# The last expert layer of a vision tower: router logits from fp32 products of tile pairs, and finished expert rows scattered to the result

**Profiler page.** One profiled execution on the slowest core, in us unless ns is written; L12 is line 12 of the kernel. 1 busy time (PEld: TensorE's weight loads), 2 busy tenths in 40 slices (PEclk: granted clock), 3 DMA queues, 4 the chain that ended last, 5 costly groups with the idle time before them and its releaser, 6 DMA issues.

```text
span 3040.5 us, 50387 instructions
## 1 busy us (share of the span) xinstructions
PE 2413.6 (79%) x19148; PEld 1172.2 (39%) x19151; DVE 1972.1 (65%) x3649; ACT 1441.3 (47%) x2768; POOL 350.0 (12%) x358
## 2 busy tenths in 40 slices
PE   4269999999999669999999999997799975650440
PEld 1034444444444334444444444436344432230330
DVE  7547655656655586899979888623777778852124
ACT  3154555555555534677765777643344432130110
POOL 5400000000000030000000000000610001405336
PEclk9659999999999857999987999865899996855675
DMA  1300000000000000000000000000000000000313
GB/s 56 98 1 1 1 1 1 1 1 1 1 1 1 1 34 1 2 2 2 2 2 2 2 2 2 2 1 1 1 1 1 1 28 0 0 0 11 54 36 46
DMA packets 49561, 30.46 MB, mean 10 GB/s; under 512 B 43886, under 2 KB 45596, under 8 KB 48956
## 3 DMA queue, kind: packets, MB, share of 16 engines
q1 hardware_dynamic: 44332, 21.05, 2.7%
q0 software_dynamic: 5008, 6.40, 1.1%
HBM read 16.25 MB, written 12.13 MB: 9 GB/s over the span
## 4 chain that ended last, share of the span: by engine, by line
PE 67%; DVE 13%; POOL 7%; issue 6%; ACT 5%; DMA 1%; SPq 1%; POOLq 0%; DVEq 0%; ACTq 0%; PEldq 0%
PE PS L2020 9%; PE PS L696 9%; PE PS L1998 8%; PE PS L2008 8%; PE PS L660 7%; PE PS L679 5%; PE PS L1118 3%; DVE A L890 3%; PE PS L1091 3%; POOL A L2141 2%; ACT A L806 2%; PE PS L1096 2%; POOL XN L1749 2%; POOL expert_rows L1743 2%; PE PS L682 2%
## 5 line engine op out<-in xcount | busy, mean ns | idle before, releaser
L890 DVE TENSOR_REDUCE A<-PS 128x2 f32<-128x512 f32 (+1 forms) x1156 | 720.0, 669 | 178.5 <-PE PS L682 83.7
L806 ACT ACTIVATE A<-PS 128x512 f32<-128x512 f32 (+1 forms) x1220 | 598.4, 545 | 265.4 <-PE PS L660 167.3
L2326 DVE TENSOR_REDUCE A<-PS 128x1 f32<-128x384 f32 x726 | 398.7, 555 | 277.8 <-PE PS L2008 250.8
L2123 ACT ACTIVATE A<-PS,A 128x384 f32<-128x384 f32 x726 | 415.8, 581 | 327.7 <-PE PS L1998 296.1
L679 PE MATMUL PS<-A 48*128 48x256 f16 (+1 forms) x2312 | 459.7, 291 | 19.2 <-DVE A L890 15.6
L660 PE MATMUL PS<-A 50*128 50x256 f16 (+2 forms) x2440 | 444.1, 272 | 34.3 <-ACT A L806 31.6
L2008 PE MATMUL PS<-A 128*128 128x384 f16 x1452 | 355.1, 329 | 1.4 <-ACT A L353 0.7
L1998 PE MATMUL PS<-A 128*128 128x384 f16 x1452 | 353.4, 328 | 0.2
L696 PE MATMUL PS<-A 128*17 128x256 f32 (+2 forms) x4880 | 311.1, 374 | 0.0
L2020 PE MATMUL PS<-A,XN 128*64 128x384 f32 x1452 | 285.3, 500 | 0.0
L660 PEld LDWEIGHTS PS<-A 50*128 50x128 f16 x2440 | 192.8, 98 | 225.3 <-ACT A L806 165.2
(11 more groups left out here) (370 smaller groups left out, 2619.7 us busy)
## 6 DMA issues: line engine op xcount, KB each, us to landing
expert_rows<-zeros POOLq DMA_DIRECT2D x1, 3072.0 KB, 15.6
A<-expert_rows SPq DMA_DIRECT2D x4, 768.0 KB, 9.2
expert_outputs<-A SPq DMA_DIRECT2D x8, 320.0 KB
tokens_scratch<-A SPq DMA_DIRECT2D x1, 2048.0 KB, 6.7
A<-A SPq DMA_DIRECT2D x128, 1.0 KB
H<-tokens_scratch SPq DMA_DIRECT2D x2, 992.0 KB
A<-in_xpad SPq DMA_DIRECT2D x1, 1584.0 KB, 9.3
A<-in_f_w SPq DMA_DIRECT2D x2, 704.0 KB, 4.9
```

The source lines that it names most:

```text
L806: nc.scalar.activation(PB[:, t % SLOTS, 2 * y:2 * y + 2, lo:hi], s_[:, :, lo:hi], ACT.Exp, scale=1.0 / SS).then_inc(b_ex, 1)
L890: nc.vector.tensor_reduce(MXB[:, m % 2, k:k + 2, kb], s_[:, :, 0:w], AX.X, ALU.max).then_inc(b_s1f, 1)
L2123: nc.scalar.activation(PT[:, n % PTS, :], PS[:, n % 3, 0:GW], ACT.Exp, scale=msc[:, 3:4]).then_inc(a_ex, 1)
L2326: nc.vector.tensor_reduce(MX[:, gi % 2, u, jj:jj + 1], PS[:, 3 + n % 3, 0:GW], AX.X, ALU.max).then_inc(a_s1f, 1)
```

**Starting point.**

| what | us |
|---|---|
| median of 3 runs | 3041.67 (3023.52 to 3042.96) |
| the profiled execution, its time and its span | 3042.7 and 3040.5 |
| TensorE busy in matmuls, share of the span | 2413.6 (79%) |
| VectorE, ScalarE, GpSimd busy | 1972.1, 1441.3, 350.0 |
| granted TensorE clock, mean of the span | 0.849 |
| granted clock from 2660 to 2740 | 0.50 |
| last layer: its mean and variance begin | at 2666.40 |
| last layer: first and last scatter to the experts' rows begin | at 2762.69 and 2846.04 |
| last layer: first transpose of the experts, last bias added | at 2853.85 and 2928.03 |
| last layer: first and last gather begin | at 2931.98 and 3022.38 |
| last layer: last addition begins, last store begins | at 3034.81 and 3036.48 |

**Reference program.**

```python
def _L1_ffn_ref(h, gate_w, gate_b, w1, b1, w2, b2):
    B, L, D = h.shape                      # here 2, 4097, 64
    E = gate_w.shape[1]                    # 8
    T = B * L
    C = max(1, math.ceil(CAPACITY_FACTOR * T / E))   # 1.25 -> 1281
    x = h.reshape(T, D)
    logits = x @ gate_w + gate_b
    probs = jax.nn.softmax(logits, axis=-1)
    idx = jnp.argmax(probs, axis=-1)
    prb = jnp.take_along_axis(probs, idx[:, None], axis=1)[:, 0]
    one_hot = jax.nn.one_hot(idx, E, dtype=jnp.float32)
    pos = (jnp.cumsum(one_hot, axis=0) * one_hot).sum(-1).astype(jnp.int32) - 1
    kept = pos < C
    pos_safe = jnp.where(kept, pos, C)
    buf = jnp.zeros((E, C, D), dtype=h.dtype).at[idx, pos_safe].set(x, mode='drop')
    hmid = jax.nn.relu(jnp.einsum('ecd,edf->ecf', buf, w1) + b1[:, None, :])
    ybuf = jnp.einsum('ecf,efd->ecd', hmid, w2) + b2[:, None, :]
    pos_g = jnp.minimum(pos, C - 1)
    y_tok = ybuf[idx, pos_g] * (prb * kept)[:, None]
    y = y_tok.reshape(B, L, D)
    return jnp.nan_to_num(y, nan=0.0, posinf=10000.0, neginf=-10000.0)
...
h = h + _L0_ffn_ref(_layernorm(h), ...)    # first expert layer, top 2 of 8
h = h + _L1_attn_ref(_layernorm(h), ...)   # a linear recurrence
h = h + _L1_ffn_ref(_layernorm(h), ...)    # last expert layer
```

**Modification.** The first expert layer's exponential moves ahead of ScalarE's copies of the transposed tokens. In the last layer the logits come from fp32 transposes of pairs of tiles and fp32 products, as in the first one. GpSimd builds rows of 68 elements: the token as it is in `H`, its negative mean, its inverse deviation, its probability, and a code that tells its place in the result; these rows are scattered to the experts. VectorE norms them behind the loads (`normed_rows`), and finishes each half of an expert's tiles as soon as its product is there (`finish`); GpSimd then scatters the finished rows to the result, 11 transfers per expert. `H` is stored to the result earlier, for tokens that no expert takes. The second DRAM buffer, the gathers and the last addition over all tiles are gone.

```diff
...
@@ -1275,10 +1275,10 @@
                 if c + 1 < PB4:
                     pairs_keep(act, PR_F, c + 1, XTF)
                 logits(c)
+            act.wait_ge(f.sh, 1)
+            nc.scalar.activation(f.LG, f.LG, ACT.Exp).then_inc(f.ex, 1)
             for c in range(NCH):
                 keep16(act, c, f.xt, f.xw, W16[:, 0:1, :], 1)
-            act.wait_ge(f.sh, 1)
-            nc.scalar.activation(f.LG, f.LG, ACT.Exp).then_inc(f.ex, 1)
             experts_act(act, f, fSL, ACT.Silu, fsc[:, 2:3])
 
...
         g_.xl = [sem("g_rows_loaded_%d" % e) for e in range(NE // 2)]
-        FCH = [(0, 17), (17, NT), (NT, NT + 17), (NT + 17, TT)]
-        g_.ga = [sem("g_rows_gathered_%d" % c) for c in range(len(FCH))]
-        g_.rst = sb("g_router_parts", [P, 3, RN], BF16)
...
+        XTG = A1[:, 0:2 * PAIRS * P].bitcast(F32)
         g_.rw = sb("g_router", [P, RN + 1 + RN])
         g_.LG, g_.OH, g_.KEY = (qa3([P, TT, NE]) for _ in range(3))
         g_.t1, g_.t2, g_.t3, g_.t4 = (qa3([P, TT]) for _ in range(4))
...
+        row_x = XN[:, :, :].rearrange("p t n -> p (t n)")[:, 0:IN_XN * ROW].rearrange("p (t n) -> p t n", n=ROW)
+        row_a = qa0([P, TT - IN_XN, ROW])
+        row_of = lambda t: row_x[:, t, :] if t < IN_XN else row_a[:, t - IN_XN, :]
+        gN = qa4([P, 2, CT, D])
+        gz, gmask = (qa4([P, 8, D]) for _ in range(2))
         limit = qa4([P, 3])
-        g_rows = nc.dram_tensor("expert_rows", (ROWS, D), F32, kind="Internal").ap()
-        g_outs = nc.dram_tensor("expert_outputs", (NE * CAP, D), F32, kind="Internal").ap()
-        zero = sb("zeros", [P, 512])
+        g_rows = nc.dram_tensor("expert_rows", (ROWS, ROW), F32, kind="Internal").ap()
+        zero = sb("zeros", [P, 8 * ROW])
 
...
         def g_sp(sp):
             sp.wait_ge(f.done, 1)
             sp.wait_ge(s_tab, 1)
-            for dst, name in ((gw1, "g_w1"), (gw2, "g_w2"), (gb1, "g_b1"), (gb2, "g_b2"), (gbias, "g_bias"), (upto, "upto")):
+            for dst, name in ((gw1, "g_w1"), (gw2, "g_w2"), (gb1, "g_b1"), (gb2, "g_b2"), (gbias, "g_bias"), (upto, "upto"), (gcode, "row_codes")):
                 sp.dma_start(dst, I[name]).then_inc(g_.inp, 16)
+            sp.wait_ge(S.add, GT + 2)
+            for b in range(B):
+                sp.dma_start(out[b, 0:(NT - 1) * P, :].rearrange("(t p) d -> p t d", p=P), H[:, b * NT:(b + 1) * NT - 1, :]).then_inc(g_.hs, 16)
+                sp.dma_start(out[b, N - 1:N, :], H[0:1, (b + 1) * NT - 1, :]).then_inc(g_.hs, 16)
             rows = g_rows.rearrange("(t p) d -> p t d", p=P)
             sp.wait_ge(g_.sc, 16 * TT)
             for e in range(NE // 2):
                 t = slice(2 * e * CT, 2 * (e + 1) * CT)
                 sp.dma_start(gX[:, t, :], rows[:, t, :]).then_inc(g_.xl[e], 16)
-            full, tail = CAP // P, CAP % P
-            for e in range(NE):
-                sp.wait_ge(g_.y, 2 * (e + 1))
-                o = g_outs[e * CAP:(e + 1) * CAP, :]
-                sp.dma_start(o[0:full * P, :].rearrange("(t p) d -> p t d", p=P), gY[:, e * CT:e * CT + full, :]).then_inc(g_.ys, 16)
-                sp.dma_start(o[full * P:CAP, :], gY[0:tail, e * CT + full, :]).then_inc(g_.ys, 16)
-            for c, (t0, t1) in enumerate(FCH):
-                b, lo, hi = t0 // NT, t0 % NT, t0 % NT + t1 - t0
-                last = hi == NT
-                sp.wait_ge(g_.fin, c + 1)
-                sp.dma_start(out[b, lo * P:(hi - last) * P, :].rearrange("(t p) d -> p t d", p=P), H[:, t0:t1 - last, :]).then_inc(o_out, 16)
-                if last:
-                    sp.dma_start(out[b, N - 1:N, :], H[0:1, t1 - 1, :]).then_inc(o_out, 16)
-            sp.wait_ge(o_out, (len(FCH) + B) * 16)
+            sp.wait_ge(g_.hs, 2 * B * 16)
+            sp.wait_ge(o_out, NE * (FULL + 1) * 16)
 
         def g_pool(pool):
+            cp = lambda ins: link(pool, p_ch, n_pool, ins)
+            pool.wait_ge(pr_t, PR_G + PB4)
+            pool.wait_ge(g_.inp, 7 * 16)
+            for v, tl in ((row_x, slice(0, IN_XN)), (row_a, slice(IN_XN, TT))):
+                cp(nc.gpsimd.tensor_copy(v[:, :, 0:D], H[:, tl, :]))
+                cp(nc.gpsimd.tensor_copy(v[:, :, D], stat[:, 0, tl]))
+                cp(nc.gpsimd.tensor_copy(v[:, :, D + 1], stat[:, 3, tl]))
+                nc.gpsimd.tensor_copy(v[:, :, D + 3], gcode[:, tl]).then_inc(g_.pay, 1)
             pool.wait_ge(g_.zero, 16)
-            pool.wait_ge(g_.row, 3)
+            pool.wait_ge(g_.row, 2)
             for t in range(TT):
-                nc.gpsimd.indirect_dma_start(g_rows, bass.IndirectOffsetOnAxis(ap=g_is[:, t:t + 1], axis=0), XN[:, t, :], None,
+                nc.gpsimd.indirect_dma_start(g_rows, bass.IndirectOffsetOnAxis(ap=g_is[:, t:t + 1], axis=0), row_of(t), None,
                                              bounds_check=ROWS - 1, oob_is_err=False).then_inc(g_.sc, 16)
             pool.wait_ge(g_.sc, 16 * TT)
-            pool.wait_ge(g_.ys, 2 * NE * 16)
-            for c, (t0, t1) in enumerate(FCH):
-                for t in range(t0, t1):
-                    nc.gpsimd.indirect_dma_start(gG[:, t, :], None, g_outs, bass.IndirectOffsetOnAxis(ap=g_ig[:, t:t + 1], axis=0),
-                                                 bounds_check=NE * CAP - 1, oob_is_err=False).then_inc(g_.ga[c], 16)
+            pool.wait_ge(g_.hs, 2 * B * 16)
+            tokens = out.rearrange("b n d -> (b n) d")
+            for e in range(NE):
+                for half, (lo, hi) in enumerate(HALVES):
+                    pool.wait_ge(g_.fin, 2 * e + half + 1)
+                    for t in range(lo, hi):
+                        k = e * CT + t
+                        nc.gpsimd.indirect_dma_start(tokens, bass.IndirectOffsetOnAxis(ap=g_id[:, k:k + 1], axis=0), gY[:, k, :], None,
+                                                     bounds_check=B * N - 1, oob_is_err=False).then_inc(o_out, 16)
 
...
             cr = lambda ins: link(dve, ln_ch, n_ln, ins)
-            dve.wait_ge(g_.inp, 6 * 16)
-            split_x(dve, n_ln, XN[:, :, :], Q2, g_.str, S2, normed)
+            dve.wait_ge(g_.inp, 7 * 16)
+            for tl in chunk_tiles:
+                nc.vector.tensor_tensor(XN[:, tl, :], XN[:, tl, :], b3(stat[:, 3, tl], D), ALU.mult).then_inc(g_.str, 1)
             cr(nc.vector.memset(ones, 1.0))
             cr(nc.vector.memset(smask, 1.0))
             cr(nc.vector.memset(smask[:, :, 0:1], 0.0))
-            softmax8(dve, g_, (g_.lk, GT + 2), gbias)
+            softmax8(dve, g_, (pr_f, PR_G + PB4), gbias)
             first_max(dve, g_, g_.t1, g_.OH, g_.KEY, g_.t3)
 
...
                                            SCN[:, :, tl].rearrange("p e t -> p t e"), ALU.add))
             cr(nc.vector.tensor_tensor(g_.KEY, g_.KEY, g_.OH, ALU.mult))
             cr(nc.vector.tensor_reduce(g_.t2, g_.KEY, AX.X, ALU.add))
-            cr(nc.vector.tensor_scalar(g_.t4, g_.t2, float(CAP), 1.0, ALU.min, ALU.max))
-            cr(nc.vector.scalar_tensor_tensor(g_.t4, g_.t3, -float(CAP), g_.t4, ALU.mult, ALU.add))
-            cr(nc.vector.tensor_scalar(g_.t4, g_.t4, NE * CAP - 1.0, None, ALU.add))
             cr(nc.vector.tensor_scalar(g_.t3, g_.t3, -float(CT * P), ROWS - 1.0, ALU.mult, ALU.add))
-            nc.vector.tensor_copy(g_ig, g_.t4).then_inc(g_.row, 1)
             cr(nc.vector.tensor_tensor(g_.t3, g_.t3, g_.t2, ALU.add))
             cr(nc.vector.tensor_scalar(g_.t2, g_.t2, float(CAP), None, ALU.is_le))
             cr(nc.vector.tensor_tensor(g_.t2, g_.t2, valid[:, :], ALU.mult))
-            cr(nc.vector.tensor_tensor(g_.t1, g_.t1, g_.t2, ALU.mult))
             cr(nc.vector.tensor_scalar(g_.t2, g_.t2, -SKIP, SKIP, ALU.mult, ALU.add))
             cr(nc.vector.tensor_tensor(g_.t3, g_.t3, g_.t2, ALU.add))
+            dve.wait_ge(g_.pay, 2)
+            cr(nc.vector.tensor_copy(row_x[:, :, D + 2], g_.t1[:, 0:IN_XN]))
+            cr(nc.vector.tensor_copy(row_a[:, :, D + 2], g_.t1[:, IN_XN:TT]))
             nc.vector.tensor_copy(g_is, g_.t3).then_inc(g_.row, 1)
             cr(nc.vector.memset(limit[:, 0:1], 1e4))
             cr(nc.vector.memset(limit[:, 1:2], -1e4))
+            last = gY.rearrange("p (e t) n -> p e t n", t=CT)[:, :, FULL, :]
+            cr(nc.vector.memset(last, 0.0))
             mask = gmask.bitcast(mybir.dt.uint32)
+
+            def normed_rows(e):
+                x = gX[:, e * CT:(e + 1) * CT, :]
+                n = gN[:, e % 2, :, :]
+                if e % 2 == 0:
+                    dve.wait_ge(g_.xl[e // 2], 16)
+                    t = slice(e * CT, (e + 2) * CT)
+                    cr(nc.vector.tensor_scalar(g_id[:, t], gX[:, t, D + 3], SKIP, None, ALU.add))
+                if e >= 2:
+                    dve.wait_ge(g_.tr, 2 * (e - 1))
+                cr(nc.vector.tensor_tensor(n, x[:, :, 0:D], x[:, :, D:D + 1].to_broadcast([P, CT, D]), ALU.add))
+                nc.vector.tensor_tensor(n, n, x[:, :, D + 1:D + 2].to_broadcast([P, CT, D]), ALU.mult).then_inc(g_.nm, 1)
 
             def kept(n):
```

(117 more changed lines are left out.)

**Effect.** New time over old: 0.9725, so faster.

The change made the kernel faster: 2948.73 us (median of 4 runs, 2940.26 to 2959.09) against 3032.6 us for the kernel before in the same measurement (median of 4, 3021.64 to 3042.96). The ratio is 0.9725, with a 95% interval of 0.9666 to 0.9785. The medians lie 84 us apart.

A forecast was written before the change was run, and what follows sets the result against it. GpSimd's 88 scatters to the result were taken to set the kernel's end. Savings of 15 (exponential), 32 (last router) and 37 us (tail) sum to 84 us, giving about 2958 us, range 2932 to 2990 us.

The forecast's parts named there:

- The first router's exponential: First expert layer: put ahead of 22 ScalarE copies, VectorE's wait falls from 16.5 to about 1 us, removing about 15 us.
- The last layer's router: Last layer: the first expert layer's route needs 25 us instead of 57 us at the same low clock, removing 32 us.
- GpSimd's filling of the rows: Last layer: building the rows takes an estimated 10 us on GpSimd, hidden behind softmax and positions.
- The tail: Behind the experts: gathers, finish and store go, GpSimd's scatters set the end, 37 us before today's end.
- 13 us of VectorE per expert: Experts' stretch: VectorE norms and finishes in about 13 us per expert, against 9 us of products.
- The first scatter: Tail: first finished tiles come some 9 us after today's read of the first expert's output, at 2878 on the old clock.
- The 88 scatters: Tail: at 1.085 us plus 0.30 each they take 113 to 127 us, ending near 3000 on the old clock.
- the drain: End of the kernel: 4 us after the last scatter, giving 3004 on the old clock.
- the time of a gather beside VectorE's work: Tail: taken as 1.085 us, plus 0.30, to price each scatter to the result.
- The way to the other side: Tail: VectorE's finishing doubles each scatter's 1.3 us; 88 need 230 us, kernel about 3065 us; slower overall given 0.02.

**Why the prediction was right, and where a term missed.**

- **Main cause.** The 84 us between the medians come from three stretches, which the traces give as 15.7, 31.3 and 34.6 us, together 81.6 us. Each has its own cause: in the first expert layer an exponential that no longer stands behind 22 copies, in the last layer's router a route that takes 25.2 instead of 57.0 us, and in the tail (from the landing of the first load of experts' rows to the end) scatters to the result that run while the experts are still computed.

- **The first router's exponential, forecast 15 us: right.** VectorE's wait for it fell from 16.47 to 0.71 us and the stretch by 15.7 us. Moved alone it made the kernel 18 us faster (13 to 25), and the same stretch 15.8 us shorter. That the copies come later cost nothing, since TensorE waited for VectorE's last weights, not for them.

- **The last layer's router, forecast 32 us: right.** The forecast took over the duration of the first expert layer's router, 25.2 us from norming to the last logits, which uses the same helper on as many tiles at the same clock. Measured: 25.2 us instead of 57.0 us, granted clock 0.50 in both. Done alone, the route brought the first scatter to the experts 31.7 us nearer to the last layer's first reduction, and made the kernel 36 to 46 us faster, more than the stretch lost.

- **GpSimd's filling of the rows, put at 10 us and hidden: hidden, but only 6 us long** (2669.47 to 2675.78). No row of before stood behind the 10 us; as VectorE needs the filled rows only at 2693.63, the sum did not depend on them. The filling was not quite free: VectorE's bias addition at 2671.97 took 1.57 us beside it instead of 0.71 us.

- **The tail, forecast 37 us: 34.6 us.** The forecast was that GpSimd's scatters would set the end, with 13 us of VectorE per expert, a figure that no row of before showed, below 14 to 16 us of scatters. Measured: 13.2 us from the first row of one finish to that of the next (2818.10 to 2831.29), and 10.4 to 11.3 us for the last ones, beside which no more rows are normed, against 11 x 1.346 = 14.8 us of scatters. Behind the first, the scatters waited for nothing but their issue gap, and they end 30 us behind VectorE's last finish. With the replacement of what is not finite left out of VectorE's finish, VectorE was done 35.4 us earlier, and the tail fell by 7.2 us only.

- **The terms of that sum.** The first scatter was forecast 24 us behind the first load's landing and came at 26.1 us: the first expert's output was read 3.3 us later than before, the first finish took 6.8 us, and GpSimd began 0.9 us behind it, 11 us for which 9 were allowed. The 88 scatters were put at 113 to 127 us, with 122 us in the sum, and took 118.5 us. The step that missed is the drain: 4 us were allowed from the end of the last scatter to the end of the kernel, taken from the last store of before, and it is 7.5 us. That store's issue begins at 3036.48 and ends at 3037.33, 3.2 us ahead of the end; with an indirect scatter as the last, 7.5 us stood in all three runs that have it. What fills them was not tried. The shorter scatters made up for the longer drain, which is luck.

```profile
3036.48 0.85 SPq L1736 DMA_DIRECT2D out_h<-H  x1
```

- **A reading that was wrong.** The forecast took 1.085 us as the time of a gather beside VectorE's work. It is the mean of all 66 gathers of before: the 42 that no operation of VectorE overlapped took 1.00 us, the 24 others 1.24 us. With 1.24 us and the gap of 0.30 us, 88 scatters come to 135 us. The 64 scatters that began before VectorE was done took 1.07 us on average. So the price was near by luck: VectorE's operations beside the scatters are 0.2 to 1.0 us long, those beside the gathers were 0.7 to 1.4 us; that this makes the difference was not tried.

- **The way to the other side**, scatters held back to twice their length beside VectorE, did not come: the longest took 1.61 us and the mean was 1.045 us, 7% above the 0.976 us of a kernel in which VectorE stood idle beside them.

- **What made the tail shorter.** It is not that there is less to move. With the scatters held until the last expert was finished, the tail was 233.9 us, 47 us longer than the 186.7 us of before: 114 us of experts with VectorE's finish, 112 us of scatters, 7.5 us of drain. Run beside the experts, 64 of the 88 scatters begin before VectorE is done, and the tail is 152.1 us. The number of transfers even rose, from 66 gathers to 88 scatters, and the experts' stretch grew from 78 us (up to the first gather) to 114 us (up to VectorE's last finish); the overlap paid for both.

- **The forecast time**, 2958 us, is 9 us above the median of 2948.7 us, and the forecast started from a median of 3041.67 us that was 3032.6 us in the measurement of the result. The difference of 84 us was met to the microsecond, which is partly luck: by the traces it is 81.6 us, and single runs of the same kernel lie up to 21 us apart. Between the traces such differences lie in the 2065 to 2085 us ahead of the change, and the shortest of them goes with a granted clock of 1.00 instead of 0.87 to 0.89 from 1900 to 1980 us; what causes this was not tried.

**What to carry to other kernels.**

Where a shared helper already runs elsewhere in the kernel, its duration there, at the same granted clock, is a good estimate for a second use: here 25.2 us in both places. The tail of small indirect transfers had a rate that their issuing engine set, 1.28 us each with that engine alone at work: ask first how early the first of them can start, and only then how many there are. With the replacement of what is not finite left out of VectorE's finish, the first scatter began 5.2 us earlier, and the tail fell by these 5.2 us and by 2.0 us that the scatters themselves took less. Before work is moved beside such a tail, compare what the other engine needs per step with what the issuing engine needs: here 13.2 us against 14.8 us. At the second expert the finished rows lay ready 3.1 us before GpSimd came to them (2824.85 and 2828.00), at the last one 27 us, so that VectorE's work had room left behind the first scatter.

**What was not expected of the hardware.**

Eight of the 88 scatters took more than 1.2 us, and each of the eight began while VectorE was in a `TENSOR_TENSOR` whose inputs both lie in SBUF. Three of them, with the operation beside them (timeline of after, rows between left out):

```profile
2816.23 0.96 DVE L1817 TENSOR_TENSOR A<-A 128x768 f32<-128x768 f32 x1
2816.49 1.55 POOL L1762 DMA_INDIRECT out_h<-A  x1 [0.30 <-issue]
...
2819.54 0.69 DVE L1843 TENSOR_TENSOR A<-A 128x512 f32<-128x512 f32 x1
2819.63 1.45 POOL L1762 DMA_INDIRECT out_h<-A  x1 [0.30 <-issue]
...
2830.42 0.96 DVE L1818 TENSOR_TENSOR A<-A 128x768 f32<-128x768 f32 x1
2830.62 1.61 POOL L1762 DMA_INDIRECT out_h<-A  x1 [0.30 <-issue]
```

Each ends 0.85 us behind the end of VectorE's operation (2817.19 and 2818.04, 2820.23 and 2821.08, 2831.38 and 2832.23), as do the other five, as if it had done only the first 0.13 us of its 0.98 us and then waited. This fits what was measured when the replacement of what is not finite was left out, which gave back only 2.0 of the 6.1 us that the scatters lose. Put down to the operation in which each scatter began, 3.8 us belong to norming, scaling and addition, which stayed, and 2.3 us to the operations left out: 1.3 us to the comparison of a value with itself, which has two SBUF inputs too (L1843 above), 0.8 us to the copies under a mask and 0.2 us to the limits.

The copies under a mask are not free of it when they are long. In the kernel before, the gathers show this: the six longest, 1.63 to 1.85 us, each began in a `COPY_PREDICATED` of 128x1024 or 128x1088.

```profile
2962.03 1.36 DVE L1836 COPY_PREDICATED A<-A 128x1088 f32<-128x1088 uint32 x1
2962.42 1.85 POOL L1749 DMA_INDIRECT XN<-expert_outputs,A  x1 [0.31 <-issue]
```

The reverse is in the trace after: VectorE's addition with two SBUF inputs began beside a copy of GpSimd that ends at 2672.96, and took 1.57 us; in the kernel with only the router's route changed, without that copy, the same addition took 0.71 us.

```profile
2669.47 3.49 POOL L1745 COPY XN<-H 128x3968 f32<-128x3968 f32 x1 [43.79 <-PE PS L432]
...
2671.97 1.57 DVE L1044 TENSOR_TENSOR A<-A 128x528 f32<-128x528 f32 x1 [19.59 <-ACT A L1872]
```

The Trainium skill, "SBUF — State Buffer", section "Who interferes with whom", says: "A DVE instruction with two SBUF inputs contends with a GpSimd instruction that reads SBUF". The trace agrees, with the 1.57 us and the eight long scatters above. The same section infers that such a `tensor_tensor` leaves the generation of DMA descriptors alone; the indirect scatters here, whose indices lie in SBUF, were held up by it all the same (the eight took 1.23 to 1.61 us instead of 0.98 us), and for them the measurement decides. Whether it is the reading of the indices or the generation of descriptors that waits was not tried.
